# Doubled q columns in the first attention's projection, its scale moved into the row minimum, and new instruction lists for five engines

### What does this kernel compute?

```python
# first attention
q = x @ wq + bq;  k = x @ wk + bk;  v = x @ wv + bv
w = einsum('bqh,bkh->bqk', q, k) / sqrt(64) + triu(ones, 1) * -1e11
x = layernorm(x + softmax(w) @ v @ wo + bo)
# twice:
h = shift_token(x)                       # right half of the row comes from the row before
q, k, v = split(h @ wqkv, 3)             # (256 x 1536)
q, k = rotary_xpos(l2norm(q) * qs, l2norm(k) * ksc)
x = x + local_attention(q, k, v) @ wo    # softmax(8 q k^T, masked) v, window 128
h = layernorm(shift_token(x)) * lg + lb
a, g = split(h @ w1 + b1, 2)
x = x + (a * gelu(g)) @ w2 + b2
# at the end
x = layernorm(x)
```

### What was edited?

The steps themselves change in three places. The array of q's and k's weights holds q's twice, as it held k's twice, and q's projection has 128 stationary columns instead of 64. The scaling of q's weights and bias is dropped; the factor -1/8 stands in the operation that adds the mask and finds the row's least score, and the mask's constant is adapted. The low part of layer 0's q weights is computed by GpSimd instead of VectorE.

```diff
-    wqk_b = place("a_wqk", [P, 3 * KE * D + 2])
+    wqk_b = place("a_wqk", [P, 4 * KE * D + 2])
...
-        def scale_wq():
-
-            dve.wait_ge(w_in, 16)
-            dve.tensor_scalar(wqk_s[:, :, 0:D], wqk_s[:, :, 0:D], -float(D) ** -0.5, None, ALU.mult).then_inc(s_wq, 1)
-            dve.tensor_scalar(bqk_s[0:D, 0:1], bqk_s[0:D, 0:1], -float(D) ** -0.5, None, ALU.mult).then_inc(s_bq, 1)
-
...
             dve.tensor_tensor_reduce(prob[:, j % 3, 0:nk], score[j % 2][:, 0:nk], cm[:, S - nk:S],
-                                     1.0, BIG, ALU.add, ALU.min, low[:, j:j + 1]).then_inc(s_low, 1)
+                                     -float(D) ** -0.5, BIG, ALU.add, ALU.min, low[:, j:j + 1]).then_inc(s_low, 1)
...
         def project_q(n):
             pe.wait_ge(xT_done, 2 * n + 2)
             if n == 0:
-                pe.wait_ge(s_wq, 1)
+                pe.wait_ge(w_in, 16)
...
-                ins = pe.matmul(turn[1][0:D], wqk_s[:, k, 0:D], xT[:, k, c], start=k == 0, stop=k == KE - 1)
+                ins = pe.matmul(turn[1][:], wqk_s[:, k, 0:P], xT[:, k, c], start=k == 0, stop=k == KE - 1)
...
-    cmask = np.where(j > i, f(MASK1), f(0))
+    cmask = np.where(j > i, f(-MASK1 * D ** 0.5), f(0))
```

All five lists are new. Nearly every stretch of them has steps that stand a few places earlier or later than before. The starts of the lists, which differ most (SyncE, then GpSimd, VectorE, TensorE):

```diff
     a.load_x(1)
+    a.load_wqk()
+    a.load_bvo()
+    t.first_row(T(0))
+    a.load_cmask()
+    a.load_wv()
+    a.load_x(3)
+    a.load_x(2)
     a.load_wo()
-    a.load_wqk()
+    a.load_tables()
     t.load_weights("q", 0, 0)
-    a.load_wv()
-    t.first_row(T(0))
...
+    t.zero_corners()
+    t.zero_start()
+    a.zero_cmask()
     a.x_plus_bo(0)
...
+    a.x_plus_bo(5)
+    a.inverse_std(1)
+    t.weights_low("q", 0, 0)
...
-    a.scale_wq()
     a.q_low(0)
-    t.weights_low("q", 0, 0)
     a.k_low(0)
...
     a.project_q(0)
     a.project_k(0)
     a.project_v(0)
-    a.stay_busy(6)
     a.scores(0)
     pe.wait_ge(a_read.xT_done, 1)
     a.scores(1)
-    a.stay_busy(7)
     a.stay_busy(8)
     pe.wait_ge(a_read.s_low, 1)
     a.scores(2)
+    pe.wait_ge(a_read.s_low, 2)
+    a.scores(3)
     pe.wait_ge(a_read.kl_done, 1)
     a.turn_probs(0, 0)
-    pe.wait_ge(a_read.s_low, 2)
-    a.scores(3)
```

More of the change, by code:

```diff
@@ L414, in project_k @@
             for k in range(KE):
-                ins = pe.matmul(turn[0][:], wqk_s[:, k, D:3 * D], xT[:, k, c], start=k == 0, stop=k == KE - 1)
+                ins = pe.matmul(turn[0][:], wqk_s[:, k, P:2 * P], xT[:, k, c], start=k == 0, stop=k == KE - 1)
             ins.then_inc(p_k, 1)
@@ L1818, in order_on_scalar @@
     t.probs_out(T(7), 1)
+    t.gated_high(Q(1), 4)
     t.mixed_out(T(7))
[L1820 removed]
     t.q_high(T(8))
+    t.k_high(T(8))
+    t.h_high(Q(2))
+    t.gelu(Q(1), 5)
     t.squares(T(9), 0)
[L1823 to L1825 removed]
+    t.o_high(T(7))
     t.gated_high(Q(1), 5)
[L1827 removed]
     t.exponential(T(8), 0)
+    t.v_out(T(8))
     t.exponential(T(8), 1)
[L1830 removed]
     t.exponential(T(8), 2)
@@ L1856, in order_on_scalar @@
     t.x_high(T(11))
+    t.o_high(T(8))
     t.gelu(Q(2), 4)
     t.gated_high(Q(2), 3)
+    t.k_high(T(10))
+    t.gelu(Q(2), 5)
+    t.gated_high(Q(2), 4)
     t.q_high(T(10))
-    t.gelu(Q(2), 5)
+    t.gated_high(Q(2), 5)
+    t.squares(T(11), 0)
+    t.weights_high("wo", 1, 0)
+    t.squares(T(11), 1)
     t.h_high(Q(3))
-    t.gated_high(Q(2), 4)
-    t.gated_high(Q(2), 5)
-    t.k_high(T(10))
-    t.squares(T(11), 0)
-    t.squares(T(11), 1)
     t.exponential(T(9), 4)
@@ L2026, in order_on_scalar @@
     t.gated_high(Q(6), 2)
+    t.gated_high(Q(6), 3)
     t.gelu(Q(6), 4)
-    t.gated_high(Q(6), 3)
     t.h_high(Q(7))
+    t.gelu(Q(6), 5)
     t.gated_high(Q(6), 4)
-    t.gelu(Q(6), 5)
     t.gated_high(Q(6), 5)
@@ L2065, in order_on_vector @@
     a.statistics(0)
+    a.variance(0)
     a.y_sum(1)
-    a.variance(0)
+    a.z_out(2)
     a.statistics(1)
-    a.z_out(2)
+    a.normed(0)
+    a.variance(1)
+    a.y_sum(2)
+    a.statistics(2)
     t.weights_low("k", 0, 0)
-    a.y_sum(2)
-    a.variance(1)
-    a.normed(0)
-    a.statistics(2)
+    t.x_low(T(0))
+    a.normed(1)
+    a.q_low(1)
+    t.weights_low("v", 0, 0)
+    t.k_cos(T(0))
+    t.k_sin(T(0), 0)
     a.z_out(3)
     a.variance(2)
-    t.x_low(T(0))
-    a.normed(1)
-    t.weights_low("v", 0, 0)
+    t.k_sin(T(0), 1)
+    t.x_low(T(1))
     a.k_low(1)
-    a.normed(2)
-    t.k_cos(T(0))
-    t.k_sin(T(0), 0)
-    t.k_sin(T(0), 1)
-    t.norms(T(0), 1)
-    t.q_sin(T(0), 0)
-    t.clip(T(0), 1)
-    t.x_low(T(1))
-    t.q_sin(T(0), 1)
-    a.q_low(1)
-    t.norms(T(0), 0)
-    t.q_cos(T(0))
-    a.y_sum(3)
-    a.least(4)
-    a.statistics(3)
+    t.q_sin(T(0), 0)
+    t.norms(T(0), 1)
+    t.clip(T(0), 1)
+    t.q_sin(T(0), 1)
+    t.q_cos(T(0))
+    a.least(4)
+    t.norms(T(0), 0)
+    a.y_sum(3)
+    a.statistics(3)
+    a.variance(3)
+    t.norms(T(1), 1)
+    t.clip(T(0), 0)
+    a.normed(2)
+    t.clip(T(1), 1)
     t.k_cos(T(1))
-    a.variance(3)
     t.k_sin(T(1), 0)
-    a.inverse_sum(4)
-    t.clip(T(0), 0)
-    t.norms(T(1), 1)
-    t.k_low(T(0))
-    t.q_sin(T(1), 0)
-    t.k_sin(T(1), 1)
-    t.q_sin(T(1), 1)
-    t.norms(T(1), 0)
-    a.v_out(1)
-    t.q_low(T(0))
-    t.clip(T(1), 1)
-    a.normed(3)
-    t.clip(T(1), 0)
-    t.q_cos(T(1))
-    t.x_low(T(2))
+    t.k_sin(T(1), 1)
+    t.k_low(T(0))
+    a.v_out(1)
+    t.q_sin(T(1), 0)
+    t.q_sin(T(1), 1)
+    t.q_low(T(0))
+    a.inverse_sum(4)
+    t.q_cos(T(1))
+    t.norms(T(1), 0)
     t.least_of(T(0), 0)
@@ L2134, in order_on_vector @@
     t.q_sin(T(2), 1)
+    t.inverse_sums(T(0), 1)
+    a.normed(4)
+    t.x_low(T(3))
     t.least_of(T(1), 0)
     t.least_of(T(1), 1)
-    t.x_low(T(3))
-    a.variance(4)
     t.q_cos(T(2))
     t.least_of(T(1), 2)
-    t.norms(T(2), 0)
     t.norms(T(2), 1)
@@ L2144, in order_on_vector @@
     t.clip(T(2), 1)
-    a.normed(4)
+    t.norms(T(2), 0)
     t.weights_low("wo", 0, 0)
@@ L2148, in order_on_vector @@
     t.clip(T(2), 0)
+    t.least_of(T(1), 5)
+    t.inverse_sums(T(1), 0)
+    t.least_of(T(1), 6)
+    t.least_of(T(1), 7)
+    a.inverse_sum(5)
+    t.k_cos(T(3))
+    t.x_low(T(4))
+    t.k_sin(T(3), 0)
+    t.k_sin(T(3), 1)
+    t.o_low(T(0))
+    a.least(6)
+    t.k_low(T(2))
+    t.inverse_sums(T(1), 1)
+    t.q_low(T(2))
     t.q_sin(T(3), 0)
+    t.norms(T(3), 1)
+    t.middle(T(0))
+    t.clip(T(3), 1)
     t.q_sin(T(3), 1)
-    t.least_of(T(1), 5)
-    t.least_of(T(1), 6)
-    t.inverse_sums(T(1), 0)
-    t.k_cos(T(3))
-    t.k_sin(T(3), 0)
-    t.least_of(T(1), 7)
-    t.k_sin(T(3), 1)
-    t.q_cos(T(3))
-    t.k_low(T(2))
-    t.o_low(T(0))
-    t.inverse_sums(T(1), 1)
-    t.x_low(T(4))
-    t.norms(T(3), 1)
-    t.q_low(T(2))
-    a.least(6)
-    t.norms(T(3), 0)
-    t.clip(T(3), 1)
-    t.middle(T(0))
-    a.inverse_sum(5)
-    a.inverse_sum(6)
-    a.z_out(5)
-    t.clip(T(3), 0)
+    t.q_cos(T(3))
     t.least_of(T(2), 0)
@@ L2175, in order_on_vector @@
     t.least_of(T(2), 2)
+    a.inverse_sum(6)
     t.least_of(T(2), 3)
     a.least(7)
+    a.z_out(5)
+    t.inverse_sums(T(2), 0)
+    t.norms(T(3), 0)
     t.least_of(T(2), 4)
+    t.clip(T(3), 0)
     t.least_of(T(2), 5)
@@ L2183, in order_on_vector @@
     a.y_sum(5)
-    t.inverse_sums(T(2), 0)
+    t.q_low(T(3))
     a.statistics(5)
     a.variance(5)
-    t.q_low(T(3))
-    t.statistics(T(0))
+    t.k_cos(T(4))
     t.k_low(T(3))
-    a.normed(5)
+    t.norms(T(4), 1)
+    t.k_sin(T(4), 0)
     t.inverse_sums(T(2), 1)
@@ L2193, in order_on_vector @@
     t.q_sin(T(4), 0)
-    t.k_cos(T(4))
+    t.clip(T(4), 1)
     t.least_of(T(3), 0)
-    t.q_sin(T(4), 1)
-    t.k_sin(T(4), 0)
-    t.middle(T(1))
-    t.k_sin(T(4), 1)
-    t.least_of(T(3), 1)
-    t.least_of(T(3), 2)
-    t.q_cos(T(4))
-    t.least_of(T(3), 3)
-    t.norms(T(4), 1)
-    t.norms(T(4), 0)
-    t.clip(T(4), 1)
-    a.z_out(6)
-    t.x_low(T(5))
+    t.least_of(T(3), 1)
+    t.k_sin(T(4), 1)
+    t.statistics(T(0))
+    t.least_of(T(3), 2)
+    t.middle(T(1))
+    t.least_of(T(3), 3)
@@ L2209, in order_on_vector @@
+    a.normed(5)
+    t.norms(T(4), 0)
+    t.q_sin(T(4), 1)
+    t.x_low(T(5))
+    a.z_out(6)
+    t.q_cos(T(4))
+    t.statistics(T(1))
+    a.y_sum(6)
     t.least_of(T(3), 4)
+    a.statistics(6)
     t.least_of(T(3), 5)
-    a.y_sum(6)
     t.least_of(T(3), 6)
-    t.statistics(T(1))
-    a.statistics(6)
+    t.least_of(T(3), 7)
+    t.clip(T(4), 0)
     a.variance(6)
-    t.least_of(T(3), 7)
+    t.q_sin(T(5), 0)
     t.inverse_sums(T(3), 0)
-    t.q_sin(T(5), 0)
     t.q_sin(T(5), 1)
+    a.z_out(7)
@@ L2220, in order_on_vector @@
+    t.k_cos(T(5))
+    t.k_sin(T(5), 0)
+    a.y_sum(7)
     a.normed(6)
-    a.z_out(7)
-    t.clip(T(4), 0)
+    t.k_low(T(4))
+    t.k_sin(T(5), 1)
     t.q_cos(T(5))
-    a.y_sum(7)
-    t.k_cos(T(5))
     t.inverse_sums(T(3), 1)
-    t.k_low(T(4))
-    t.k_sin(T(5), 0)
-    t.k_sin(T(5), 1)
+    t.q_low(T(4))
+    t.norms(T(5), 1)
+    t.o_low(T(2))
+    t.x_low(T(6))
     a.statistics(7)
-    t.x_low(T(6))
-    t.q_low(T(4))
-    t.o_low(T(2))
-    t.norms(T(5), 1)
```

(178 more changed lines are left out.)

998 lines of the change are left out of this document (477 added, 521 removed).

### What does the profiler show before the change?

One profiled execution on the slowest core, in us unless ns is written; L12 is line 12 of the kernel. 1 busy time (PEld: TensorE's weight loads), 2 busy tenths in 40 slices (PEclk: granted clock), 3 DMA queues, 4 the chain that ended last, 5 costly groups with the idle time before them and its releaser, 6 DMA issues.

```text
span 355.1 us, 8408 instructions; the slowest of 8 cores (351.2 to 355.1 us)
## 1 busy us (share of the span) xinstructions
PE 336.4 (95%) x2788; PEld 294.4 (83%) x2788; DVE 281.9 (79%) x822; ACT 280.0 (79%) x662; POOL 272.0 (77%) x285
## 2 busy tenths in 40 slices
PE   8998999999999999899899999989999899999792
PEld 7666878888887988888798898978898789989792
DVE  0488999989899887889889888957868868685664
ACT  2363679899689999888789998999998999853340
POOL 0288878999999999689597699978997878756112
PEclk9999999999999999999999999999999999999998
DMA  6950141011123420000212010024131011000001
GB/s 143 308 191 1 32 116 78 7 32 40 60 72 87 148 70 7 10 2 7 91 38 62 2 30 2 7 91 130 33 108 38 1 44 26 10 24 25 15 30 45
DMA packets 12959, 20.13 MB, mean 57 GB/s; under 512 B 2306, under 2 KB 7668, under 8 KB 12788
## 3 DMA queue, kind: packets, MB, share of 16 engines
q1 hardware_dynamic: 12916, 19.59, 19.2%
HBM read 13.29 MB, written 1.05 MB: 40 GB/s over the span
## 4 chain that ended last, share of the span: by engine, by line
PE 73%; DVE 9%; ACT 6%; issue 5%; DMA 4%; SPq 1%; DVEq 0%; POOL 0%; POOLq 0%; ACTq 0%
PE p_pair L156 13%; PE p_pair L157 11%; PE p_pair L158 11%; PE p_values L1227 5%; PE p_mixed L156 5%; PE p_mixed L158 4%; PE p_mixed L157 4%; PE p_turn L1208 3%; DMA x_mid_and_shifted<-x_mid_and_shifted 2%; PE p_turn L1182 2%; DMA a_wqk<-in_wqk 2%; PE p_turn L1188 2%; PE p_turn L1215 1%; PE p_values L465 1%; PE p_turn L454 1%
## 5 line engine op out<-in xcount | busy, mean ns | idle before, releaser
L885 ACT ACTIVATE prob<-prob,least 128x256 f32<-128x256 f32 (+1 forms) x128 | 62.2, 489 | 2.7 <-DVE least L1040 2.2
L753 POOL TENSOR_TENSOR inv_norm<-norm_clipped,minus_half 128x8 f32<-128x8 f32 x32 | 53.2, 1664 | 10.5 <-DVE norm_clipped L1016 10.5
L1040 DVE CUSTOM_DVE_ANT_0 prob<-p_pair,mask,inv_norm 128x256 f32<-128x256 f32 (+1 forms) x128 | 55.1, 459 | 6.0 <-PE p_pair L158 5.1
L156 PE MATMUL p_pair<-hT_h,w_h 128*128 128x256 f32 (+1 forms) x176 | 51.5, 292 | 3.1 <-DVE hT_l L1096 3.0
L158 PE MATMUL p_pair<-hT_h,w_l 128*128 128x256 f32 (+1 forms) x176 | 49.6, 282 | 0.0
L157 PE MATMUL p_pair<-hT_l,w_h 128*128 128x256 f32 (+1 forms) x176 | 49.6, 282 | 0.0
L156 PE MATMUL p_pair<-wqkv_h,xT_h 128*128 128x512 f32 x96 | 40.9, 427 | 2.7 <-DVE k_sin L1000 1.4
L157 PE MATMUL p_pair<-wqkv_l,xT_h 128*128 128x512 f32 x96 | 38.0, 396 | 0.0
L158 PE MATMUL p_pair<-wqkv_h,xT_l 128*128 128x512 f32 x96 | 37.7, 392 | 0.0
L156 PEld LDWEIGHTS p_pair<-hT_h,w_h 128*128 128x128 f32 (+1 forms) x176 | 33.2, 189 | 4.1 <-issue 3.6
L157 PEld LDWEIGHTS p_pair<-hT_l,w_h 128*128 128x128 f32 (+1 forms) x176 | 33.3, 189 | 0.1
(11 more groups left out here) (183 smaller groups left out, 1176.8 us busy)
## 6 DMA issues: line engine op xcount, KB each, us to landing
v_prev_first<-v_own_first SPq DMA_DIRECT2D x32, 128.0 KB, 2.3
wqkv_as_it_came<-in_w_all SPq DMA_DIRECT2D x6, 512.0 KB, 6.1
w_as_it_came<-in_w_all SPq DMA_DIRECT2D x4, 704.0 KB, 5.9
w_as_it_came<-in_w_all SPq DMA_DIRECT2D x2, 640.0 KB, 4.0
x_rows<-in_x SPq DMA_DIRECT2D x4, 256.0 KB, 5.6
rope_tab<-in_tab_base SPq DMA_DIRECT2D x1, 1024.0 KB, 8.0
wo_as_it_came<-in_w_all SPq DMA_DIRECT2D x2, 512.0 KB, 7.4
rope_tab<-in_tab_base SPq DMA_DIRECT2D x2, 512.0 KB, 3.4
```

Source lines behind the costliest of these rows:

```text
L156: pe.matmul(out, lh, rh, start=start, stop=False)
L753: pool.tensor_tensor(r[:, t.slot(2), heads], rt[:, heads], half[:, heads], ALU.pow).then_inc(pool_r[n], 1)
L885: act.activation(prob[:, h, cols], prob[:, h, cols], ACT.Exp, bias=least[:, h:h + 1], scale=-1.0, accum_out=rsum[:, h:h + 1]).then_inc(act ...
L1040: dve.tensor_tensor_reduce(prob[:, h, cols], p_score[h % 2][:, c0 + cols.start:c0 + cols.stop], mask[:, a.slot(2), cols], r[:, a.slot(2), ...
```

### How fast was the old version?

| | |
|---|---|
| median of 3 runs | 357.5 us |
| the profiled execution's own time | 356.87 us |
| its span on the slowest core | 355.1 us (351.2 to 355.1 over the cores) |
| TensorE matmul busy | 336.4 us (95%) |
| VectorE busy | 281.9 us (79%) |
| ScalarE busy | 280.0 us (79%) |
| GpSimd busy | 272.0 us (77%) |
| TensorE in the chain that ended last | 73% |
| granted TensorE clock, mean over the cores | 0.995 to 0.998 of full speed |

### What did the forecast say?

The prediction took TensorE to bound the kernel almost everywhere after the first 40 us. It summed 357.5 - 1.3 (head) - 0.5 (first window) = 355.7 us, range 353.0 to 358.3.

### Faster or slower?

Run time went down by 1.3%.

The changed kernel takes 353.48 us (median of 4 runs, 353.01 to 353.57) against 357.4 us for the kernel before in the same comparison (357.04 to 358.93): a ratio of 0.9868, with a 95% interval of 0.9837 to 0.9898. By the two medians alone it is 3.9 us or 1.1%, which lies inside that interval. Its profiled execution took 353.51 us with a span of 351.7 us on the slowest core. Nine further kernels were run on three chips. In nearly all runs of six of them, and in one run of a seventh, two or more cores had a mean granted TensorE clock near 0.915 and took about 16 us longer; the traces show 0.81 for some 160 us on such cores. Where that is so, the text compares cores with a mean granted clock of 0.989 or more (called undisturbed here), whose median spans read: kernel before 353.9 us (median of all such cores of 27 runs beside the variants, 353.85 to 354.05 by chip), changed kernel 350.55 us.

What follows compares the result with a forecast made beforehand.

Steps and rivals of the forecast that it cites:

- the stage behind the projection: First window, where TensorE idles 1.5 us between 30 and 40 us: reordered projections and tables gain perhaps 0.5 us.
- the lists from 60 us on: From 60 us to the tail: the new lists gain nothing, as TensorE is already nearly full.
- the head's 1.3 us: Start, up to q's first projection: 1.25 us from two issues, 0.37 us from scaling, less 0.3 us for the larger load.
- q's low weights off VectorE: Behind the head: q's low weights leave VectorE, those of k and v stay; no size of its own.
- The 128 columns "cost nothing": q's projection: 128 instead of 64 stationary columns cost nothing, as k's projection with 128 streams the same columns.
- The way to the other side: GpSimd, loaded with q's low part, delivers late; TensorE waits some 2 us more, giving 359.5 us; slower had chance 0.11.

### Why the prediction had the direction and not the size

The main cause of the gain is the new order of the first 60 us. On cores with a mean granted clock of 0.989 or more (undisturbed ones), the kernel with the new steps and lists up to there and the old lists behind took 352.05 us against 354.05 us for the kernel before, by four cores. With the new lists behind in both, the new head took 350.55 us and the old one 353.65 us. So the head is worth 2.0 to 3.1 of the 3.3 to 3.5 us that a typical core gained. The doubled columns have no part in it: with 64 columns put back the kernel took 353.14 us, a ratio of 0.9864, against 0.9868 for the whole change.

- **355.7 us, a gain of 1.8 us, was forecast; 353.48 us, a gain of 3.9 us, was measured.** The direction held, and the range of 353.0 to 358.3 us held the time at its edge. The sum was too small by half. The steps that failed are the stage behind the projection (0.5 us forecast, 1.5 us measured) and the lists from 60 us on (nothing forecast, 0.4 us on a typical core and 1.1 us of spread measured); the head's 1.3 us was made up of wrong parts.
- **The head, 1.3 us at the start of q's first projection: mis-sized.** It was to be 1.25 us from two issues removed ahead of the weight load and 0.37 us from the scaling, less 0.3 us for the larger load, an estimate for which no row was named. On the median of eight cores the projection starts 0.8 us earlier (8.4 us instead of 9.2). The load took 6.0 us instead of 5.1, so it landed only 0.4 us earlier, at 8.2 us. With the two issues put ahead again it landed at 8.3 us, and undisturbed cores took 350.2 us, no worse than the change's 350.55 us. The scaling counted: on seven of eight cores before, the projection started 0.3 to 0.4 us behind the landing, and on three of eight it now starts 0.1 to 0.2 us behind it, while zeros and turns of x hold the others.
- **What the sum left out behind the projection.** The first score product starts at 13.7 instead of 15.0 us, 1.3 us earlier. That this equals the forecast is luck. The 0.5 us more came because two things no longer stand ahead of it: a group of zeros on TensorE (15.19 to 15.60 us on the slowest core) and q's low weights (1.23 us) on VectorE, ahead of the attention's k. This is read from the traces and wasn't run alone.
- **The zero products.** With four groups of them moved behind both turns of x, q's projection started at 10.6 us and undisturbed cores took 351.75 us, 1.2 us more. So the new order needs them where they are. They aren't shown to be what the change gained: before, TensorE waited 0.2 to 1.9 us for the weights ahead of q's projection on six of eight cores, so their rate did not hold it there.
- **The stage from 24 to 40 us, forecast at 0.5 us: mis-sized.** VectorE's k_sin ends 2.8 us earlier on the median core, 1.5 us more than the 1.3 us at the first score product, and TensorE's wait of 1.4 us for it is gone. That its place in the list does this is read from the two traces and wasn't run alone.
- **q's low weights off VectorE: no gain in itself.** With them back on VectorE behind k's, undisturbed cores took 350.3 us. What had to be undone was their place ahead of the attention's k: with the new load order and the old VectorE list TensorE waited 5.1 us for that k, and the kernel took 366.14 us.
- **Nothing from 60 us on: failed too.** With the old steps and lists up to 60 us and the new ones behind, the kernel took 356.72 us, a ratio of 0.995 (0.9931 to 0.9968). The typical core gained 0.4 us of it (1.5 us behind the new head, by four cores); the slowest core's distance to the median core fell from 2.3 to 1.2 us. The metric is the slowest core, and the forecast went by the rows of one core. The spread goes with the clock: 70 of 216 cores of the kernel before had a mean granted clock of 0.992 or less and were 1.2 us and more slower than the others, against 1 of 78 with the new lists behind the same head. Where the cores of the kernel before lost it was not traced. A variant with the old lists lost it for some 3 us near 177 us on two cores, behind a wait of 1.37 us that the new lists cut to some 0.55 us; that the wait is the reason is open.
- **The 128 columns "cost nothing": true of the product; for the kernel it is open.** The four records of q's projection took 1.94 to 1.96 us in the changed kernel and 1.90 us where a core ran it at full rate before. But the changed steps alone, with the old lists, put 16 of 32 cores at a mean granted clock near 0.915, and 370.2 us; the kernel before had none in 27 runs. Whether the columns or another of these steps bring it wasn't separated. The changed kernel's own four runs had no such core, so its measured time doesn't contain this cost.
- **The way to the other side**, GpSimd overloaded by q's low part, did not come: GpSimd was busy 9.41 of 10 us between 30 and 40 us, and TensorE did not wait.

### What carries over to other kernels?

Filler products have a place as well as a number: look where they bridge the wait for the first operands, and at the length of one record to see at which rate they run. A load issued earlier need not land earlier by as much: read the landing. A load order and an engine's list belong together; a load moved back turns the step that needs it into a stall for all that stands behind it in that list. Where the metric is the slowest of several cores, read the spans and granted clocks of all of them before giving a stage "nothing": a wait that costs one core its length can go with a clock fall on another. Compare variants by cores with the same clock.

### What did the runs show of the hardware?

- **A granted clock of 0.81 for some 159 us.** In variants of the changed kernel it set in at 12 to 14 us, 4 to 5 us behind the start of q's projection where that was looked at, ended at 171 to 173 us, came for two neighbouring cores at a time, and cost 16 us. In the profiled run of the changed steps alone cores 2 to 5 had it and the four others did not. Rows of a core that had it (stretch, then TensorE, TensorE weight load, VectorE, ScalarE, GpSimd, granted clock):

```profile
9.00:30.00 21.00, 21.00 (x107) 14.07 (x107) 12.72 (x37) 10.39 (x21) 12.98 (x20) 0.85 0.65 205
30.00:160.00 130.00, 130.00 (x951) 111.59 (x950) 107.71 (x323) 100.81 (x249) 106.00 (x100) 0.81 0.19 52
```

The same core was back near full clock (0.99 from 170 us to the end) under the same kind of load. The Trainium skill, page "TensorE: Matmul & The Clock Gate", section "Seeing it yourself", tells of a peak-current limiter that sets the clock of a whole die to 13/16 once a third core runs dense matmuls, and holds it while the load lasts. The value agrees with 0.81; here it held for pairs of cores and ended under load. In two executions of variants all four cores of one die had a mean of 0.81 to 0.83 and took 387 to 394 us. The changed kernel's profiled run had 0.81 for about 4 us, near 187 to 191 us on core 3, on the four cores of one die. Which operands bring it is open.
- **VectorE's subtraction beside GpSimd's.** The low part of 128x1024 weights took 2.69 us on VectorE (from 23.20 us) while GpSimd did another one in 2.35 us, and 1.23 us in the kernel before, where GpSimd was idle until 14.46 us:

```profile
22.45 2.35 POOL L831 TENSOR_TENSOR wqkv_l<-wqkv_as_it_came,wqkv_h 128x1024 fp32r<-128x1024 f32 x1
```

```profile
13.47 1.23 DVE L841 TENSOR_TENSOR wqkv_l<-wqkv_as_it_came,wqkv_h 128x1024 fp32r<-128x1024 f32 x1
```

Moving the second piece to GpSimd thus bought nothing. The Trainium skill, page "SBUF — State Buffer", section "SBUF: two separate sides", says that a VectorE operation with two SBUF inputs and a GpSimd operation that reads SBUF take turns at a shared pair of ports; the trace agrees: GpSimd's ended at 24.80 us, VectorE's 1.09 us later.
- **Half clock for some 3 us at a time is dear on the slowest core.** Core 7 of the kernel with the changed steps alone waited 2.32 us for a_wqk and then ran q's projection at a granted clock of 0.50, in 3.56 us where the changed kernel took 1.95:

```profile
9.74 3.56 PE L414 MATMUL p_turn<-a_xT,a_wqk 128*128 128x512 f32 x4 [2.32 <-DMA a_wqk<-in_wqk]
```

It had 0.50 again near 178 us. Its mean is 0.986 and its span 357.6 us, against 0.996 and 354.9 us for core 1, whose granted clock held at both places.
